# The head of a fused adapter FFN in another order, with half of x on ScalarE's DMA queue

## The edit

In the list of TensorE, chunk 1 for the first half of the tokens now follows chunk 0 directly, then both adapter projections, then chunk 0 of the second half, with the adapter product of chunk 0 between its two parts. The lists of ScalarE and VectorE follow that order, the masked projection gets a buffer for each half, and the plain chunks use other PSUM banks. The first half of x is issued by ScalarE's DMA queue; SyncE issues the two parts of the first weights, then the ids, and holds the second chunk's weights until x slice 1 has landed; GpSimd's loads wait for x slice 3. The B rows of chunk 1 are issued ahead of chunk 2's weights. The splits of the down adapter's B and of the routers are spread over other iterations of the loop.

```diff
@@ -54,7 +54,7 @@
 SLOTS = 7
 T1, T2, T3, T4 = range(4)
 
-PLAIN_BANKS = {(0, 0): (4, 5), (1, 0): (6, 7), (0, 1): (0, 1), (1, 1): (4, 5), (2, 0): (0, 1), (2, 1): (6, 7)}
+PLAIN_BANKS = {(0, 0): (4, 5), (1, 0): (6, 7), (0, 1): (0, 1), (1, 1): (2, 3), (2, 0): (4, 5), (2, 1): (6, 7)}
 ITEMS = HALVES * FC
 LATE = 4
 TDB = (3, 4)
@@ -123,7 +123,7 @@
         wd_raw = ring("wd_raw", 186.5, 2, [P, D], F32, 2)
         ad_raw = at("ad_raw", 198.5, [P, B, FC, RANK])
         ADN = ring("ADN", 204, 4, [P, 2, HS * RANK], F32R, 0.5)
-        TM = at("TM", 206, [PAIR, 4, QT])
+        TM = ring("TM", 206, HALVES, [PAIR, 4, QT], F32, 8)
         TDM = at("TDM", 206, [P, TOK])
         bd_raw = at("bd_raw", 208, [HS * RANK, HALVES, D])
         TD1 = at("TD1", 208, [P, TOK], F32R)
@@ -221,16 +221,10 @@
             def load_w0(j):
                 sp.dma_start(w_raw[:, 2 * j:2 * j + 2, :], w_gu[0, :, 2 * j * QT:2 * j * QT + 2 * QT]).then_inc(w0_in[j], 16)
 
-            def load_x(k):
-                sp.dma_start(XF[:, k, half(0)], x[0, :, k, :]).then_inc(x_in[k], 16)
-
+            load_w0(0)
+            load_w0(1)
             sp.dma_start(ids_sb[:, :], ids[0:1, :]).then_inc(ids_in, 16)
-            load_w0(0)
-            load_x(0)
-            load_x(1)
-            load_w0(1)
-            load_x(2)
-            load_x(3)
+            sp.wait_ge(x_in[1], 16)
             sp.dma_start(w_sum[:, :, :], w_gu[1]).then_inc(w1_in, 16)
             sp.wait_ge(ids_in, 16)
             who = {}
@@ -263,8 +257,8 @@
             load_a(0)
             load_a(1)
             load_b(0)
+            load_b(1)
             load_w(2)
-            load_b(1)
             for b in range(B):
                 sp.dma_start(ad_raw[:, b, :, :], a_dn[bass.DynSlice(who[b], 1)].rearrange("a p n -> p (a n)")).then_inc(ad_in, 16)
             load_b(2)
@@ -275,6 +269,8 @@
             load_wd(2)
             load_b(4)
             load_w(4)
+            sp.wait_ge(r_copy, 2)
+            sp.wait_ge(r_lo, 2)
             for b in range(B):
                 sp.dma_start(bd_raw[RANK * (b % HS):RANK * (b % HS) + RANK, b // HS, :],
                              b_dn[bass.DynSlice(who[b], 1)].rearrange("a r n -> r (a n)")).then_inc(bd_in, 16)
@@ -307,7 +303,7 @@
             nc.gpsimd.memset(f32(idle[:, :]), 0.0).then_inc(idle_zero, 1)
             nc.gpsimd.memset(warm[:, :], 0.0).then_inc(warm_zero, 1)
             nc.gpsimd.memset(f32(RT[:, :]), 0.0).then_inc(rt_zero, 1)
-            pool.wait_ge(x_in[1], 16)
+            pool.wait_ge(x_in[3], 16)
             pool.dma_start(cst[:, :], consts[:, :]).then_inc(cst_in, 16)
             for k in range(KD):
                 pool.dma_start(XF[:, k, half(1)], x[1, :, k, :]).then_inc(x_in[KD + k], 16)
@@ -319,6 +315,8 @@
             def high(dst, src):
                 return nc.scalar.activation(dst, src, ACT.Copy)
 
+            for k in range(KD):
+                act.dma_start(XF[:, k, half(0)], x[0, :, k, :]).then_inc(x_in[k], 16)
             act.wait_ge(warm_zero, 1)
             nc.scalar.activation(warm[:, :], warm[:, :], ACT.Silu)
@@ -354,8 +352,8 @@
 
             def rhs_gu(h):
                 act.wait_ge(t_masked, 4 * h + 4)
-                high(RGU[0:PAIR, h], TM[:, :, :]).then_inc(r_hi, 1)
-                high(RGU[2 * PAIR:3 * PAIR, h], TM[:, :, :]).then_inc(r_copy, 1)
+                high(RGU[0:PAIR, h], TM[h][:, :, :]).then_inc(r_hi, 1)
+                high(RGU[2 * PAIR:3 * PAIR, h], TM[h][:, :, :]).then_inc(r_copy, 1)
 
             def split_t(t):
                 act.wait_ge(tx_sum, t + 1)
@@ -369,7 +367,7 @@
                 nc.scalar.activation(sil[h][:, :], gate[:, :], ACT.Silu).then_inc(sil_done[h], 1)
 
             def seed(c):
-                act.wait_ge(sil_done[1], c) if c > PLAIN else act.wait_ge(act_done[0], PLAIN)
+                act.wait_ge(sil_done[1], c)
                 act.wait_ge(p1_done, c - PLAIN + 1)
                 high(Y[:, :], X[:, :]).then_inc(seeded, 1)
@@ -415,11 +413,11 @@
                 high(ADN[n % 4][:, 0, :].rearrange("p (b r) -> p b r", r=RANK), ad_raw[:, h * HS:(h + 1) * HS, f, :])
                 high(WDH[wd_slot(n)][:, :], wd_raw[n % 2][:, :]).then_inc(wd_hi, 1)
 
-            def split_bd():
+            def split_bd(j):
+                act.wait_ge(r_copy, 2)
+                act.wait_ge(r_lo, 2)
                 act.wait_ge(bd_in, 16 * B)
-                high(BD1[0:64, :, :], bd_raw[:, :, :])
-                high(BD1[64:128, :, :], bd_raw[:, :, :])
-                high(BD2[0:64, :, :], bd_raw[:, :, :]).then_inc(bd_hi, 1)
+                high((BD1[0:64], BD1[64:128], BD2[0:64])[j], bd_raw[:, :, :]).then_inc(bd_hi, 1)
 
             def split_rt(i):
                 act.wait_ge(rt_in, 16)
@@ -439,22 +437,24 @@
             split_x(2)
             split_x(3)
             split_w(1)
-            split_a(0)
             split_x(4)
             split_x(5)
+            split_a(0)
+            split_x(6)
+            split_x(7)
             split_a(1)
             split_b(0)
             rhs_gu(0)
             split_b(1)
-            split_x(6)
-            split_x(7)
+            rhs_gu(1)
             silu(0, 0)
             silu(1, 0)
-            rhs_gu(1)
-            for t in (T1, T2, T3, T4):
-                split_t(t)
+            split_t(T1)
             silu(0, 1)
             split_w(2)
+            split_t(T2)
+            split_t(T3)
+            split_t(T4)
             split_b(2)
             split_act0(0)
             split_wd(0)
@@ -494,10 +494,10 @@
                 else:
                     split_act1(FC + 1)
                     split_wd(FC + 1)
-                if c == 6:
-                    split_bd()
-                if c in (7, 8):
-                    split_rt(c - 7)
+                if c in (5, 6, 7):
+                    split_bd(c - 5)
+                if c in (8, 9):
+                    split_rt(c - 8)
             split_act0(FC - 1)
             silu(FC - 1, 1)
@@ -624,18 +624,16 @@
 
             def mask_t(h):
                 dve.wait_ge(t_done, h + 1)
-                if h:
-                    dve.wait_ge(r_copy, h)
                 for q in range(4):
                     p, r = q % 2, slice(q * PAIR, q * PAIR + PAIR)
-                    nc.vector.tensor_tensor(TM[:, q, :].rearrange("p (b n) -> p b n", b=2),
+                    nc.vector.tensor_tensor(TM[h][:, q, :].rearrange("p (b n) -> p b n", b=2),
                                             TGU[h][r, p * QT:(p + 1) * QT].rearrange("p (b n) -> p b n", b=2),
                                             pair_mask[r, 2 * p:2 * p + 2].unsqueeze(2).to_broadcast([PAIR, 2, P]), ALU.mult).then_inc(t_masked, 1)
 
             def rhs_gu(h):
                 dve.wait_ge(t_masked, 4 * h + 4)
                 dve.wait_ge(r_hi, h + 1)
-                rest(RGU[PAIR:2 * PAIR, h], TM[:, :, :], RGU[0:PAIR, h]).then_inc(r_lo, 1)
+                rest(RGU[PAIR:2 * PAIR, h], TM[h][:, :, :], RGU[0:PAIR, h]).then_inc(r_lo, 1)
 
             def sum_t(t):
                 k01, k23 = XF[:, 0:2], XF[:, 2:4]
@@ -706,32 +704,32 @@
             split_x(2)
             split_x(3)
             split_w(1)
-            split_a(0)
             split_x(4)
             split_x(5)
+            split_a(0)
+            split_x(6)
+            split_x(7)
             split_a(1)
-            split_b(0)
+            sum_t(T1)
             dve.wait_ge(cst_in, 16)
             mask_t(0)
+            split_b(0)
             rhs_gu(0)
+            mask_t(1)
             split_b(1)
-            split_x(6)
-            split_x(7)
+            rhs_gu(1)
             act_plain(0, 0)
             act_plain(1, 0)
-            sum_t(T1)
-            mask_t(1)
             sum_t(T2)
-            rhs_gu(1)
+            split_t(T1)
+            act_plain(0, 1)
+            split_w(2)
             sum_t(T3)
             sum_t(T4)
-            split_t(T1)
             split_t(T2)
-            act_plain(0, 1)
-            split_w(2)
             split_t(T3)
+            split_t(T4)
             split_b(2)
-            split_t(T4)
             split_act0(0)
             split_wd(0)
             act_plain(1, 1)
@@ -772,18 +770,18 @@
                 else:
                     split_act1(FC + 1)
                     split_wd(FC + 1)
-                if c == 6:
-                    dve.wait_ge(bd_hi, 1)
-                    rest(BD2[64:128, :, :], bd_raw[:, :, :], BD1[0:64, :, :]).then_inc(bd_lo, 1)
-                if c in (7, 8):
-                    dve.wait_ge(rt_hi, c - 6)
-                    for k in range(KD):
-                        last = rest(rt(c - 7, k, E, PAIR), rt_raw[:, c - 7, k, :], rt(c - 7, k, E))
-                    last.then_inc(rt_lo, 1)
-                if c == 9:
-                    nc.vector.tensor_copy(SEL[:, :], cst[:, C_SEL:C_SEL + P]).then_inc(sel_ready, 1)
                 act_0(c)
                 up_1(c)
+                if c == 5:
```

(30 more changed lines are left out.)

## The program it belongs to

```python
def lora_add(base, inp, A, B):
    Ab = A[layer_idx][lora_indices]
    Bb = B[layer_idx][lora_indices]
    t = jnp.einsum('bri,bni->bnr', Ab, inp)
    return base + jnp.einsum('bor,bnr->bno', Bb, t) * SCALE
gate = lora_add(jnp.einsum('bnh,fh->bnf', x, W_gate), x, A_gate, B_gate)
up = lora_add(jnp.einsum('bnh,fh->bnf', x, W_up), x, A_up, B_up)
act = jax.nn.silu(gate) * up
down = lora_add(jnp.einsum('bnf,hf->bnh', act, W_down), act, A_down, B_down)
...
x = x + _L0_ffn_ref(_L0_cond_ref(x, ...), ...)
x = x + _L1_ffn_ref(_L1_cond_ref(x, ...), ...)
```

## The kernel as it stood

| | before |
|---|---|
| median of 3 runs | 324.7 us (323.93 to 324.8) |
| profiled execution | 324.34 us, span 322.3 us |
| TensorE matmul busy | 308.1 us (96%) |
| VectorE busy | 191.7 us (59%) |
| ScalarE busy | 147.2 us (46%) |
| DMA | 23.54 MB, mean 73 GB/s |
| granted clock, 25 to 30 us | 0.87 |
| granted clock, 30 to 35 us | 0.50 |

### Its profile

The page is one execution under the profiler, slowest core; times in us unless marked ns, Lnnn a source line. Parts: engine busy times, 40 slices in busy tenths (PEclk is TensorE's granted clock), DMA queues, the critical chain, the costliest instruction groups (busy, mean ns, idle before and its releaser), DMA issues.

```text
span 322.3 us, 4081 instructions
## 1 busy us (share of the span) xinstructions
PE 308.1 (96%) x1370; PEld 248.1 (77%) x1370; DVE 191.7 (59%) x379; ACT 147.2 (46%) x245; POOL 4.9 (2%) x13
## 2 busy tenths in 40 slices
PE   7694999999999998999999999999999999999995
PEld 5473788888888886888888878888887878778784
DVE  2465699744575738657565568854636475552444
ACT  4447396471656484665745554732306240310100
POOL 3200000000000000000000000000000000000000
PEclk9997799999999999999999999999999999999999
DMA  6834104431202030320103562305000000000303
GB/s 187 289 104 102 59 2 124 121 104 49 99 17 98 17 110 6 110 92 13 34 3 97 195 260 65 96 4 197 0 0 1 2 0 0 2 0 0 130 2 130
DMA packets 13142, 23.54 MB, mean 73 GB/s; under 512 B 2850, under 2 KB 6306, under 8 KB 12738
## 3 DMA queue, kind: packets, MB, share of 16 engines
q1 hardware_dynamic: 12722, 22.13, 21.4%
q0 software_dynamic: 400, 1.16, 1.1%
HBM read 21.18 MB, written 2.10 MB: 72 GB/s over the span
## 4 chain that ended last, share of the span: by engine, by line
PE 86%; SPq 4%; ACT 4%; DVE 3%; issue 2%; DMA 1%; ACTq 0%
PE bank L918 25%; PE bank L919 25%; PE bank L920 25%; PE bank L935 3%; ACT BGU L320 2%; PE bank L982 2%; PE bank L981 1%; SPq L240 1%; PE bank L1143 1%; PE bank L1144 1%; SPq L241 1%; ACT BD L320 1%; DVE XF L911 1%; SPq L248 1%; ACT RGU L320 1%
## 5 line engine op out<-in xcount | busy, mean ns | idle before, releaser
L918 PE MATMUL bank<-PH,WSH 128*128 128x512 f32 x88 | 34.6, 393 | 1.5 <-DVE act L670 1.5
L919 PE MATMUL bank<-PL,WSH 128*128 128x512 f32 x88 | 34.5, 392 | 0.0
L920 PE MATMUL bank<-PH,WSL 128*128 128x512 f32 x88 | 34.3, 389 | 0.0
L918 PE MATMUL bank<-PH,LH 128*128 128x512 f32 x80 | 31.6, 395 | 0.0
L920 PE MATMUL bank<-PH,LL 128*128 128x512 f32 x80 | 31.2, 389 | 0.0
L919 PE MATMUL bank<-PL,LH 128*128 128x512 f32 x80 | 31.1, 389 | 0.0
L919 PE MATMUL bank<-TXL,WSH 128*128 128x512 f32 x64 | 25.0, 391 | 0.0
L918 PE MATMUL bank<-TXH,WSH 128*128 128x512 f32 x64 | 25.0, 391 | 0.0
L920 PE MATMUL bank<-TXH,WSL 128*128 128x512 f32 x64 | 24.9, 389 | 0.0
L320 ACT ACTIVATE BGU<-b_raw 32x1024 fp32r<-32x1024 f32 x22 | 23.3, 1059 | 2.2 <-DMA b_raw<-in_b_gu 1.8
L586 DVE TENSOR_TENSOR BGU<-b_raw,BGU 32x1024 fp32r<-32x1024 f32 x11 | 13.4, 1217 | 15.2 <-ACT BGU L320 15.1
(11 more groups left out here) (172 smaller groups left out, 658.8 us busy)
## 6 DMA issues: line engine op xcount, KB each, us to landing
wd_raw<-in_w_dn SPq DMA_DIRECT2D x22, 256.0 KB, 2.7
w_raw<-in_w_gu SPq DMA_DIRECT2D x9, 512.0 KB, 3.6
l_raw<-in_l_w SPq DMA_DIRECT2D x2, 1536.0 KB, 6.2
out_t<-XF SPq DMA_DIRECT2D x8, 256.0 KB, 2.1
b_raw<-in_b_gu SPq DMA_DIRECT2D x88, 16.0 KB, 1.7
XF<-in_x SPq DMA_DIRECT2D x4, 256.0 KB, 5.4
XF<-in_x POOLq DMA_DIRECT2D x4, 256.0 KB, 6.0
q_sc<-in_q_scale SPq DMA_DIRECT2D x1, 1024.0 KB, 4.9
```

The source lines that it names most:

```text
L918: nc.tensor.matmul(bank, wh, mh, start=start, stop=False, skip_group_check=True)
L919: nc.tensor.matmul(bank, wh, ml, start=False, stop=False, skip_group_check=True)
L920: return nc.tensor.matmul(bank, wl, mh, start=False, stop=stop, skip_group_check=True)
```

## A guess before measuring

TensorE, 96% busy, bounds the kernel, with gains only in its head; then VectorE limits it. Chunk 2's adapter product near 44.9 instead of 53.54 us, the loop unchanged: 324.7 - 8.7 = 316.0 us, range 312.5 to 319.5.

## Timing with the edit

Run time went down by 3.3%.

The kernel after takes 313.8 us (median; 313.12 to 314.14), the kernel before 324.51 us (323.93 to 324.8) on the same chip: the ratio is 0.9669, 95% interval 0.9647 to 0.9692. That is 10.7 us less; 8.7 us were forecast. The profiled execution took 313.12 us, the fastest of the four; its span is 311.3 us against 322.3 us. In the names, H and L end the high part and the rest of a split operand: P is x, A the adapter's A, WS a chunk's weights; BGU are the adapter's B rows and RGU the right-hand side of the adapter product.

The account below looks back on a forecast made before the run.

Parts of the forecast that it names:

- The waits: In the head, TensorE waits 2.9, 2.4 and 1.8 us, 7.1 us together, which the new order could win.
- The clock: Around 33 us, matmuls start 0.42 us apart instead of about 0.23: about 2 us over ten products, 1 us on adapter products.
- The further 1 us: Slow adapter products in the head cost about 1 us more, beside the 2 us over ten products around 33 us.
- Chunk 0: At the start, chunk 0's later x slices arrive late; some 1.5 us were put on this.
- VectorE as the limit: After the first projection, near 21 us, VectorE's 21.4 us of work and 2.5 us of waits put chunk 2's adapter product near 44.9 us.
- the loop over the chunks runs without waits: In the old kernel's loop, TensorE has no waits, so only the head leaves something to win.
- after it the loop follows as before: Behind chunk 2's adapter product, the loop runs as in the old kernel; no gain was claimed there.
- The price of the loads: In SyncE's list, the adapter loads start about 2.5 us later, as the price of the new order.

## Afterwards

### Why the prediction was right in direction and 2 us too small

The main cause of the measured 10.7 us is that the new order of the work took 5 us of waits out of TensorE's first 45 us, and with them the fall of its clock (1.9 us). With the old loads put back under the new order the kernel took 312.58 us, 0.965 of the old kernel's time, as against 313.8 us or 0.967 for the changed kernel; with the new loads put on the old order it took 326.94 us against 324.22 us for the old kernel on the same chip. The order carries the gain, the other queue does not. The issue of chunk 1's B rows ahead of chunk 2's weights went with the order in these runs; its share was not tried.

In the traces, chunk 2's adapter product starts 9.2 us sooner (44.35 instead of 53.54 us). On TensorE's timeline these are 5.0 us of waits, 1.9 us of slow projection, about 0.7 us of a slow adapter product and 1.5 us of chunk 0. The loop over the chunks gave another 1.8 us.

- **The waits.** The prediction counted 7.1 us of waits: 2.9 us for the first adapter half, 2.4 us for the split B of chunk 1, 1.8 us for the right-hand side of the adapter product. It expected a little under 2 us of new ones ahead of chunk 2's adapter product and a gap of 0.7 us early on. Measured in the changed kernel: 1.28 us ahead of that product, 0.46 us early on, and 0.55 us ahead of another adapter product, which it did not have. That is 7.1 - 2.3 = 4.8 us net, and 5.0 us with the old wait of 0.20 us in front of the second projection. The size was right.
- **The clock.** The prediction put 2 us on the second projection and 1 us on the adapter products. In the kernel before the granted clock was 0.50 from 30 to 35 us, the level of 1.2 GHz, after TensorE had worked only 0.79 of the 5 us before. With matmuls on zeros in the gaps of the old kernel the clock stayed at 1.00, the second projection took 2.84 us instead of 4.74 us, and the kernel 322.36 us instead of 324.22 us. So 1.9 us are the clock's, and this term was right. The further 1 us was not: in that run, the faster adapter product was followed by a wait of 0.68 us for the split of x, where 0.20 us had stood. The changed kernel saves this stretch another way, as it splits that part of x earlier. In the trace of the kernel before, matmuls of 512 columns start 0.42 to 0.43 us apart at the low level and 0.226 to 0.23 us apart at the full clock. The Trainium skill, page "TensorE: Matmul & The Clock Gate", section "Part 1: The HAM clock gate (the "warmup" mystery)", gives 426.7 ns from start to start for 512 columns at 1.2 GHz and 215.7 ns at 2.4 GHz. The trace agrees with the first; for the second these traces have more, and here the measurement decides.
- **Chunk 0.** 1.5 us were expected; its last matmul started at 11.86 us instead of 13.32 us. But this is not all due to the loads: with the old loads under the new order it started at 12.23 us in one execution. Nor did it pass through to the end: without the changed kernel's hold on the second chunk's weights, chunk 0 ended 0.69 us later and chunk 2's adapter product still started 0.69 us sooner. So part of the agreement in this term is luck.
- **VectorE as the limit.** The prediction counted 21.4 us of VectorE work and 2.5 us of its waits from the first mask on (23.9 us), from 21 us, and put chunk 2's adapter product at 44.9 us. Measured: 23.0 us in all from the first mask, at 21.26 us, to the end of that split B, and the product at 44.35 us. It came 0.6 us sooner than forecast: the stretch took 0.9 us less than counted and began 0.3 us later.
- **The step that failed: "the loop over the chunks runs without waits", and so "after it the loop follows as before".** The loop of the old kernel had one wait, of 1.54 us, at 123 us. There, between two chunks, VectorE waited 1.86 us for ScalarE's three copies of the down adapter's B, subtracted for 1.22 us, and only then did the multiply that frees TensorE's bank. This wait stood in the profile's list for the kernel before. The change spreads the copies over three iterations and puts VectorE's part behind the multiply. Up to there the traces are 9.08 us apart, behind it 10.87 us. With only the loop's splits put back (those of the down adapter's B and of the routers) the changed kernel took 315.47 us instead of 313.8 us (0.973 of the old kernel's time instead of 0.967), with a wait of 1.57 us at 114 us. These 1.7 us are most of the 2.0 us that the forecast of 8.7 us lacked.
- **The price of the loads.** The prediction saw that the adapter loads would start some 2.5 us later (they started 2.0 us later, at 7.41 us instead of 5.38 us), and took that as the cost of a benefit. No benefit is left at the end. Taking away one wait, by which SyncE holds its list until a part of x has landed, gave 312.65 us against 313.86 us for the changed kernel on the same chip. In the traces 0.7 us of these 1.2 us are seen, where VectorE's waits for the B rows go; where the rest is in the medians stays open.

The Trainium skill, page "DMA: Bandwidth & Descriptors", section "Issuing engines are not separate DMA queues", says that DMAs started by several engines end in the same 16 DMA engines and save only the issuing engine's time. The traces agree that the engines are shared. Over the first 10 us the DMA engines moved a mean of 220 GB/s before (111, then 329 in the two halves) and 229 GB/s after (167, then 291). With x on ScalarE's queue its first slice was split at 5.30 us instead of 5.81 us, but the first weights, which had landed by 4.03 us, landed by 4.98 us.

### What to carry to other kernels

Read every line of the wait list of the limiting engine, also the one that occurs once: a single wait of 1.5 us deep in a loop was worth nearly as much as the low clock's 1.9 us. Put work with no near reader (a late weight's split) behind the operation that frees a bank, and spread it; put back together, the two cost 1.7 us here, and neither was tried alone. Before small loads are held back for larger ones, follow what the small ones release: here the ids and the adapter rows (64 KB of A and 16 KB of B at a time) set the pace, and with the hold on them taken away the kernel was 1.2 us faster, although chunk 0 ended later.

### What the runs showed of the hardware that was not expected

- Matmuls on a zeroed tile, 24 of them in three gaps, held the granted clock at 1.00 and made the kernel 1.9 us faster although they do nothing for it. In the run with the new loads alone, TensorE stood idle for 5.55 us up to 18.30 us, and the granted clock was 0.69 from 15 to 20 us and 0.63 from 20 to 25 us. The kernel before stood idle for 2.91 us up to 16.62 us, and its clock stayed at 1.00 from 10 to 25 us.
- The landing of the same loads varied: with the same code for them, x slice 2 was split at 9.49 us in the kernel before, at 9.28 us in the run with filled gaps, and at 8.00 us with the old loads under the new order. What makes it vary was not tried, and it is why the share of the loads in chunk 0's gain stays between 0.4 and 1.5 us.
- Four loads issued by ScalarE took 1.85 us of its time and put its table load from 0.74 to 2.62 us. This cost nothing here, since the first weights landed only at 4.98 us.
